# A graph network's second propagation step rewritten: Y0 and W in one loop from h on chip, the first norm inside the bodies, the support product behind them

## The chip, the cores and the metric

One core of a Trainium2 chip runs the whole kernel in one launch. The metric is the device time of that launch in microseconds, lower is better. TensorE has the matmuls, VectorE (DVE) and ScalarE (ACT) work on both memories, GpSimd (POOL) on SBUF, and SP issues most DMAs. PSUM holds what TensorE writes; everything else lies in SBUF or DRAM.

## The reference, cut to what matters

Four graph layers with a norm ahead of each and a residual around each; the change lies in the first layer's second step and what follows it up to the second layer's first product.

```
h  = relu(layernorm(x))                      # x: 2048 x 512
R  = (S + I) / row sums                      # S = adj, 2048 x 2048
Xf, Xa, Z = h, h, 0
for s in (0, 1):
    A  = softmax of the largest logits of Xa W1 W2 (Xa W3)^T that hold 0.9 of the mass, per row
    Xf = R @ Xf
    Xa = A @ Xa
    Z  = Z + Xf @ U1[s] + Xa @ U2[s]
y  = h + Z
x1 = x + layernorm(y) * gamma + beta         # the first norm
h2 = relu(layernorm(x1))
x2 = x1 + adj @ (h2 @ weight) + bias         # h2 @ weight: the support product
...
```

## The kernel before, in words

The rows are cut into 16 tiles of 128 (T = 16, G = 8 pairs). Every matrix that TensorE multiplies is split into two float16 parts, high and low, and each product is three matmuls (helper product, lines 166 to 174): high x high, high x low, low x high. The stages run one after the other: stage_head (h, queries and keys of step 0), stage_first (step 0), stage_second (step 1), stage_finish (first norm, h2, support product), stage_layer1 (second layer), stage_near (the last two layers, short forms). Between most stages stands stage_done (line 91): semaphores are cleared and all engines meet at a barrier. Each engine runs its own instruction list in order; semaphores join them.

**stage_second** (line 1873). Step 1 is rewritten with products taken out of the sums: W = Xa U21, Y0 = h + Xa U20 and B1 (from stage_first) give y = Y0 + R B1 (rows, "r") + A W ("a"). It begins with a load of xt, the turned Xa, in four chunks of 1 MB from DRAM (SP, line 1933), and with queries and keys of all tiles (queries, weighed). Then:

- TensorE makes logits of tiles 0 to 3 with W of two tiles behind each (values, line 1985), W of the other tiles, and Y0 of 16 tiles (begin_y, line 1992), for which h comes back tile by tile from DRAM (m.nat[H1]; lines 1942 and 1949, a store in stage_head at 1306). ScalarE copies each from PSUM (2117, 2122), VectorE makes W's low part (2231). Four PSUM banks go round. Y0 goes to DRAM and comes back.
- Eight bodies, p = 1 to 8, each for the tiles t = 2p-2 and t + 1 (TensorE, lines 2079 to 2096): turn_e transposes e of a tile (2027), rows multiplies a panel of the adjacency with B1 in quarters, leave_rest subtracts the high part (2035), logits of the tiles two pairs ahead (2014, 2015), attend multiplies the turned e with W. ScalarE splits e (2128, 2133), takes exponentials (963) and probe passes; VectorE finds maxima (1133), cuts, sorts and adds.
- Search (line 929) finds the threshold that holds 0.9 of a row's mass. For a pair p: guess on GpSimd (986 to 1024, some 30 tiny operations, each waiting for the one before), two probe passes of ScalarE over e (Relu and Sign with sums, 2144 and 2147), newton on GpSimd after each (1048 on), leave_room (1100 to 1127). Then VectorE: cut_below (1146), gather_top (1152), sort_top (eight rounds, 1170 and 1175), settle, cut_e (1226), which lets turn_e of that pair go (TensorE waits for sel.cut). In the old order probe(p+1, second) and probe(p+2, first) stand in body p of ScalarE, and the first stands at the end, behind two exponentials; VectorE takes the maximum of q = 2(p+2) before its sort. Only one PSUM area holds logits, so logits of a tile wait for the exponential of the tile before.
- y goes to DRAM after add_r and add_a (2238, 2244).

**stage_finish** (line 2301) loads y and x per tile, takes y's mean and variance on VectorE, the inverse root on GpSimd (2413), the norm on ScalarE (2430), gamma and beta on GpSimd (2414, 2420), x1 and its norm, relu (2437), split (2441, 2424), TensorE's transposes and the support product (2451, 2391), in a staggered loop over tiles. sup and x1 stay on chip for stage_layer1, which follows without a barrier of stage_done.

## Time and profile before

| what | value |
|---|---|
| median of 3 runs | 1730.4 us (1729.33 to 1732.52) |
| the profiled execution, its own time | 1733.82 us |
| its span, first to last instruction | 1732.0 us |
| mean granted TensorE clock | 0.935 |
| busy: PE, DVE, ACT, POOL | 1453.3, 1159.6, 644.7, 576.3 us |
| bytes read from and written to HBM | 146.25 and 62.00 MB |

The profile is one execution. Busy time of an engine is the union of its instructions; a timeline row gives start, duration and operation, and in square brackets the idle time of the engine before it and what ended that. A granted clock of 1 is 2.4 GHz, half is 1.2 GHz. The rows that the prediction uses stand in a section below.

### The profile page before, as it was taken

What the parts mean: (1) busy time and instruction counts of PE and PEld (TensorE: products, weight loads), DVE (VectorE), ACT (ScalarE), POOL (GpSimd) and SP (SyncE); (2) the same over time, 40 slices, a digit from 0 to 9 for tenths busy, and PEclk for the clock granted to TensorE, in tenths of its full rate; (3) what the DMA queues carried; (4) which work ended last, traced back from release to release, by engine and by line L of the source; (5) the groups of instructions that cost most, each with busy time, mean ns of one, the idle gap of its engine ahead of it and who ended that gap; (6) DMA issues with size and microseconds to landing.
All of it is one profiled execution on the core that took longest, in us unless ns stands there. A gap on an engine that the chain in (4) does not pass through costs nothing. (4 is left out here: it accounts for less than half of the span.)

```text
span 1732.0 us, 22552 instructions
## 1 busy us (share of the span) xinstructions
PE 1453.3 (84%) x7547; PEld 724.1 (42%) x7547; DVE 1159.6 (67%) x3041; ACT 644.7 (37%) x916; POOL 576.3 (33%) x1286
## 2 busy tenths in 40 slices
PE   5887769999999968887669999999545799996596
PEld 3543235444455433333324444444222344443364
DVE  4664688888889515555748988993166367667594
ACT  4643424434343215626265445511044222222132
POOL 2322413322233001604434543500077332221771
PEclk9999879999999989998879999999869999998798
DMA  4754444355433061140111111221331255451662
GB/s 167 266 184 145 158 170 163 120 174 176 146 135 110 25 250 55 61 146 25 37 37 63 47 43 68 74 73 49 113 118 61 83 180 185 174 201 65 199 221 75
DMA packets 67552, 209.79 MB, mean 121 GB/s; under 512 B 8418, under 2 KB 8418, under 8 KB 54372
## 3 DMA queue, kind: packets, MB, share of 16 engines
q1 hardware_dynamic: 53316, 176.28, 29.5%
q10 hardware_dynamic: 10272, 19.01, 2.9%
q0 software_dynamic: 3840, 12.98, 2.6%
q8 instruction: 61, 1.00, 0.2%
q14 instruction: 63, 0.52, 0.1%
HBM read 146.25 MB, written 62.00 MB: 120 GB/s over the span
## 5 line engine op out<-in xcount | busy, mean ns | idle before, releaser
L1133 DVE TENSOR_REDUCE p_table<-p_logits 128x1 f32<-128x2048 f32 x32 | 73.2, 2286 | 79.8 <-PE p_logits L2015 69.7
L1152 DVE MAX8 p_cand<-p_below 128x8 f32<-128x64 f32 (+1 forms) x832 | 121.6, 225 | 2.9
L986 POOL TENSOR_SCALAR p_table<-p_table 128x2 f32<-128x2 f32 x16 | 8.0, 502 | 313.6 <-ACT p_e L963 229.7
L171 PE MATMUL l_o<-sup,late_panel 128*128 128x512 f16 x256 | 97.0, 379 | 1.7 <-PEq L2323 1.7
L171 PE MATMUL p_out_a<-xa,p_et 128*128 128x512 f16 x256 | 97.0, 379 | 1.6 <-ACT p_a L1719 1.6
L171 PE MATMUL p_out_r<-p_xb,p_panel 128*128 128x512 f16 x256 | 97.8, 382 | 0.0
L172 PE MATMUL p_out_r<-p_xb,p_panel 128*128 128x512 f16 x256 | 97.8, 382 | 0.0
L173 PE MATMUL p_out_r<-p_xb,p_panel 128*128 128x512 f16 x256 | 97.6, 381 | 0.0
L171 PE MATMUL p_out_r<-xv,panel 128*128 128x512 f16 x256 | 97.4, 380 | 0.0
L172 PE MATMUL p_out_r<-xv,panel 128*128 128x512 f16 x256 | 97.3, 380 | 0.0
L173 PE MATMUL p_out_r<-xv,panel 128*128 128x512 f16 x256 | 97.1, 379 | 0.0
L173 PE MATMUL p_out_a<-p_xw,p_room 128*128 128x512 f16 x256 | 97.0, 379 | 0.0
L172 PE MATMUL p_out_a<-xa,p_et 128*128 128x512 f16 x256 | 97.0, 379 | 0.0
L173 PE MATMUL p_out_a<-xa,p_et 128*128 128x512 f16 x256 | 97.0, 379 | 0.0
L171 PE MATMUL p_out_a<-p_xw,p_room 128*128 128x512 f16 x256 | 97.0, 379 | 0.0
L172 PE MATMUL p_out_a<-p_xw,p_room 128*128 128x512 f16 x256 | 97.0, 379 | 0.0
L173 PE MATMUL l_o<-sup,late_panel 128*128 128x512 f16 x256 | 97.0, 379 | 0.0
L172 PE MATMUL l_o<-sup,late_panel 128*128 128x512 f16 x256 | 97.0, 379 | 0.0
L2144 ACT ACTIVATE p_unused<-p_room,p_table 128x2048 f16<-128x2048 f32 x32 | 64.2, 2007 | 56.3 <-POOL p_table L1024 55.8
L1048 POOL TENSOR_SCALAR p_table<-p_table 128x2 f32<-128x2 f32 x16 | 13.4, 839 | 188.5 <-ACT p_unused L2147 188.3
L963 ACT ACTIVATE p_e<-p_logits,p_table 128x2048 f32<-128x2048 f32 x16 | 31.5, 1967 | 118.6 <-DVE p_table L1138 118.6
L1170 DVE MAX8 p_top<-p_cand 128x8 f32<-128x256 f32 (+1 forms) x208 | 70.3, 379 | 6.5
(398 smaller groups left out, 3828.1 us busy)
## 6 DMA issues: line engine op xcount, KB each, us to landing
raw_panel<-in_adj_panels SPq DMA_DIRECT2D x16, 1024.0 KB, 6.5
first_row<-in_adj SPq DMA_DIRECT2D x16, 1024.0 KB, 6.8
panels<-panel SPq DMA_DIRECT2D x16, 1024.0 KB, 9.1
p_panel<-panels SPq DMA_DIRECT2D x16, 1024.0 KB, 4.9
late_panel<-panels SPq DMA_DIRECT2D x16, 1024.0 KB, 5.2
n_adj_row<-in_adj SPq DMA_DIRECT2D x8, 1024.0 KB, 5.8
y<-p_u SPq DMA_DIRECT2D x32, 256.0 KB, 2.0
near<-in_adj SPq DMA_DIRECT2D x8, 1024.0 KB, 8.1
```

The source lines that it names most:

```text
L171: pe.matmul(out, ah, bh, start=start and i == 0, stop=False)
L172: pe.matmul(out, ah, bl, start=False, stop=False)
L173: last = pe.matmul(out, al, bh, start=False, stop=stop and i == n - 1)
L963: act.activation(self.e[:, t % (2 * self.E)], self.ps_l[:, :], ACT.Exp, bias=self.val["neg_max"][:, par, b:b + 1], scale=L, accum_out=self ...
L986: pool.tensor_scalar(v["goal"], v["total"], P_TOP, None, ALU.mult)
L1048: pool.tensor_scalar(v["count"], v["sign"], 0.5, N / 2, ALU.mult, ALU.add).then_inc(self.guessing, 1)
L1133: dve.tensor_reduce(self.val["row_max"][:, par, b:b + 1], self.ps_l[:, :], AX.X, ALU.max)
L1152: dve.max(self.cand[:, b, g], self.below[:, b, g * self.width:min(N, (g + 1) * self.width)])
L1170: dve.max(self.top[:, b, eight], self.cand[:, b].rearrange("p g k -> p (g k)"))
L2144: act.activation(unused[:, :], source, ACT.Relu, bias=bias, scale=1.0, accum_out=sel.val["over"][:, p % 3, b:b + 1]).then_inc(sel.probed, 1)
```

## The change

All stages of the fast path share one area m.room of 8 x 2048 floats per partition and one pair of panels; xa (h, split) stays on chip from stage_head through stage_second. stage_head no longer stores h to DRAM, and its buffers are parts of the area. stage_first loads chunks 0 and 1 of xt at its end. In stage_second Y0 and W of a tile are made one after the other, W over h's place; pair 0 is searched and cut beside them, and both probe passes of pair 1. In body p ScalarE's order is e copies, squares of the two tiles of the pair before (for the first norm's variance), first probe pass of pair p+1, norms, exponential of q, second pass, exponential of q+1. VectorE takes two sort rounds before the maximum of q; add_a also sums y. GpSimd makes the norm's scale and shift, and x1 = norm * gamma + (x + beta). x1 of tiles 0 to 9 goes to DRAM and comes back when e's place is free; that of 10 to 15 goes to its place at once. stage_finish is gone; behind the bodies stand relu, transposes and support product for the tiles in the order 8 to 13, 0 to 7, 14, 15. stage_done now follows it. stage_layer1 reads x1, sup and panel from their new places; stage_near uses the area for four buffers.

```diff
 # stage_head, SP
-                    if t < T:
-                        sp.wait_ge(low, t + 1)
-                        sp.dma_start(m.nat[H1][t], xa[:, t]).then_inc(nat_stored, 16)
 # stage_first, SP
+                sp.wait_ge(row_summed, T)
+                for c in range(2):
+                    for b in range(2):
+                        sp.wait_ge(turned_stored[b], 32 * (c + 1))
+                    sp.dma_start(m.xt[:, 4 * c:4 * c + 4]
...
 # stage_second, SP (in the bodies)
+                    if p > 1:
+                        sp.wait_ge(x1_made, l + 2)
+                        if l < direct:
+                            for i in range(2):
+                                sp.dma_start(m.x1[l + i], y[:, (l + i) % 4]).then_inc(x1_stored, 16)
+                        load_x(l + 2)
+                        load_x(l + 3)
...
 # stage_second, TensorE
-                    wait(pe, w_low, min(T, T + t - 3))
-                    wait(pe, y0_made, t - 3)
-                    pe.wait_ge(h_loaded[b], 16 * (t // 2 + 1))
-                    pe.matmul(bank(t), m.ident_sw[:, :], h[:, b, 0], start=True, stop=False)
...
+                    wait(pe, y0_made, t - 1)
+                    pe.matmul(bank(2 * t), m.ident_sw[:, :], m.xa[:, t, 0], start=True, stop=False)
...
-                for t in range(4):
-                    logits_of(t)
-                    values(2 * t)
-                    values(2 * t + 1)
-                for t in range(8, T):
+                for t in range(T):
+                    if t < 4:
+                        logits_of(t)
+                    if t == 5:
+                        logits_of(4)
+                    if t == 8:
+                        logits_of(5)
+                    begin_y(t)
                     values(t)
...
+                for i in range(T + 1):
+                    if i < T:
+                        turn_h2(i)
+                    if i:
+                        support(i - 1)
 # ScalarE, one body
+                    if p > 1:
+                        square(l)
+                        square(l + 1)
+                    probe(p + 1, 0, 0)
+                    probe(p + 1, 0, 1)
+                    if p > 1:
+                        norm(l)
+                        norm(l + 1)
                     if q < T:
                         sel.exponential(act, q)
+                    probe(p + 1, 1, 0)
+                    probe(p + 1, 1, 1)
+                    if q < T:
                         sel.exponential(act, q + 1)
 # GpSimd, one body
+                    if p > 1:
+                        center(two(l))
+                        shift_x(l)
+                        shift_x(l + 1)
+                        spread(two(l))
                     sel.newton(pool, p + 1, 0)
+                    if p > 1:
+                        dress(l)
+                        dress(l + 1)
                     sel.newton(pool, p + 1, 1)
 # GpSimd, dress: two operations on 128 x 512
+                    step(pool.tensor_tensor(y[:, t % 4], y[:, t % 4], gamma, ALU.mult))
+                    pool.tensor_tensor(x1_at(m, t) if t >= direct else y[:, t % 4], y[:, t % 4], x[:, t % 2], ALU.add).then_inc(x1_made, 1)
 # VectorE, beside Y0 and W
+                sel.peak(dve, 5)
+                sel.cut_below(dve, 0)
+                values(8)
+                sel.gather_top(dve, 0)
+                values(9)
+                sel.gather_top(dve, 1)
+                values(10)
+                sel.sort_begin(dve, 0)
+                sel.sort_rounds(dve, 0, 2)
+                values(11)
...
+                sel.settle(dve, 0)
+                values(14)
+                sel.cut_e(dve, 0, 0)
+                sel.cut_e(dve, 0, 1)
 # ScalarE, the tail
+                for i in range(4):
+                    relu(i)
+                square(T - 2)
+                norm(T - 2)
+                for i in range(T + 1):
+                    if i < T:
+                        turn_copy(i)
+                        relu(i + 4)
+                    if i == 0:
+                        square(T - 1)
+                    if i == 1:
+                        norm(T - 1)
+                    if i:
+                        high_s(i - 1)
```

## Rows read from the trace of the kernel before

**Rows 1.** Stages: from:to, length, PE, PEld, DVE, ACT, POOL busy, clock, DMA share, GB/s.

```profile
659.70:794.30 134.60, 108.26 (x464) 45.56 (x464) 68.33 (x190) 62.89 (x76) 41.46 (x172) 0.92 0.21 67
...
794.30:1237.60 443.30, 406.16 (x1968) 197.27 (x1968) 327.09 (x1122) 184.64 (x244) 150.25 (x517) 0.96 0.14 51
...
1237.60:1370.00 132.40, 62.42 (x320) 28.77 (x320) 69.26 (x193) 52.01 (x80) 80.32 (x80) 0.79 0.28 94
```

**Rows 2.** Timeline at the seam of stage_first and stage_second, ScalarE's, SP's, TensorE's.

```profile
617.59 0.34 ACTq L1731 DMA_DIRECT2D turned<-p_turned  x1
...
620.77 4.84 SPq L1933 DMA_DIRECT2D p_room<-turned  x4
...
629.39 0.61 PE L171 MATMUL p_logits<-p_room,w 128*128 128x512 f16 x1 [12.50 <-DMA p_room<-turned]
```

**Rows 3.** TensorE's groups in the W and Y0 stretch: busy, mean ns, idle before.

```profile
L2014 PE MATMUL p_logits<-k_high,qw 128*128 128x512 f16 x24 | 11.1, 461 | 14.7 <-ACT p_room L963 9.7 <-DVE qw L2220 5.0
...
L1999 PE MATMUL p_out_r<-p_u,ident_sw 128*128 128x512 f16 x8 | 3.0, 379 | 6.1 <-DMA p_u<-nat 6.1
...
L1999 PE MATMUL p_out_a<-p_u,ident_sw 128*128 128x512 f16 x8 | 3.0, 377 | 4.9 <-DMA p_u<-nat 4.9
```

**Rows 4.** Timeline: VectorE's cut of pair 0, and TensorE's first transposes of e.

```profile
716.46 2.35 DVE L1146 SCALAR_TENSOR_TENSOR p_below<-p_room,p_table 128x2048 f32<-128x2048 f32 x1 [3.25 <-POOL p_table L1127]
...
753.41 2.35 DVE L1226 SCALAR_TENSOR_TENSOR p_room<-p_below,check,p_room 128x2048 f32<-128x2048 f32 x1
...
794.34 3.65 PE L2027 MATMUL p_logits<-ident,p_room 128*128 128x128 f32 x16 [5.46 <-ACT p_room L963]
```

**Rows 5.** Timeline in body 2: ScalarE's probe pass of pair 3, TensorE's next matmul.

```profile
872.32 2.00 ACT L2144 ACTIVATE p_unused<-p_room,p_table 128x2048 f16<-128x2048 f32 x1 [26.54 <-POOL p_table L1024]
...
881.31 2.07 PE L2035 MATMUL p_logits<-p_room,minus_ident 128*128 128x512 f16 x4 [28.24 <-ACT p_room L2128]
```

**Rows 6.** Bodies 1, 3 and 7, from turn_e to turn_e; columns as in rows 1.

```profile
794.34:848.08 53.74, 52.91 (x252) 26.64 (x252) 44.40 (x158) 29.04 (x36) 16.80 (x50) 0.97 0.07 25
...
931.24:984.88 53.64, 51.89 (x252) 24.93 (x252) 48.09 (x163) 28.64 (x37) 25.02 (x86) 1.00 0.17 60
...
1142.35:1189.87 47.52, 47.52 (x237) 23.51 (x236) 40.19 (x154) 8.21 (x16) 0.00 (x0) 1.00 0.19 67
```

**Rows 7.** Timeline in body 3: VectorE's maximum, ScalarE's pass, GpSimd's steps.

```profile
951.21 2.29 DVE L1133 TENSOR_REDUCE p_table<-p_logits 128x1 f32<-128x2048 f32 x1 [2.99 <-PE p_logits L2015]
...
948.16 2.04 ACT L2144 ACTIVATE p_unused<-p_room,p_table 128x2048 f16<-128x2048 f32 x1
...
929.00 2.22 POOL L926 TENSOR_SCALAR p_table<-p_table 128x2 int32<-128x2 f32 x1
...
956.82 0.19 POOL L1048 TENSOR_SCALAR p_table<-p_table 128x2 f32<-128x2 f32 x1 [12.94 <-ACT p_unused L2147]
...
967.67 0.19 POOL L1127 TENSOR_TENSOR p_table<-p_table 128x2 f32<-128x2 f32 x1
```

**Rows 8.** stage_finish: TensorE's timeline, one tile's turn, groups, VectorE's timeline.

```profile
1264.65 1.03 PE L182 MATMUL o_bank<-ident,o_split 128*128 128x128 f16 x8 [27.09 <-POOL o_split L2424]
...
1338.85 0.62 PE L182 MATMUL o_bank<-ident,o_split 128*128 128x128 f16 x8 [3.50 <-POOL o_split L2424]
...
1328.70:1335.40 6.70, 3.21 (x20) 1.54 (x20) 4.31 (x13) 3.21 (x5) 5.08 (x6) 1.00 0.19 71
...
L2420 POOL TENSOR_TENSOR x1s<-o_y,o_gamma 128x512 f32<-128x512 f32 x16 | 20.2, 1263 | 8.1 <-ACT o_y L2430 8.1
...
L2430 ACT ACTIVATE o_y<-o_y,o_parts 128x512 f32<-128x512 f32 x16 | 13.0, 813 | 81.1 <-DVE o_parts L2373 81.1
...
1251.35 0.97 DVE L2373 SCALAR_TENSOR_TENSOR o_parts<-o_moments,o_parts 128x1 f32<-128x1 f32 x1
...
1256.65 0.16 DVE L2373 SCALAR_TENSOR_TENSOR o_parts<-o_moments,o_parts 128x1 f32<-128x1 f32 x1
```

**Rows 9.** Timeline of TensorE at the start of stage_layer1.

```profile
1370.04 0.38 PE L171 MATMUL l_o<-sup,late_panel 128*128 128x512 f16 x1 [1.68 <-PEq L2323]
```

More of the change, by code:

```diff
@@ L1166, in sort_top, with sort_rounds @@
         dve.tensor_tensor(self.prefix[:, :, 0], self.m.check[:, 0, self.s, pair], v["goal"], ALU.subtract)
-        for r in range(self.M // 8):
+    def sort_rounds(self, dve, first, last):
+        for r in range(first, last):
             eight = slice(8 * r, 8 * r + 8)
@@ L1966, in _ @@
+                sp.wait_ge(a_ready, T)
+                for i in range(4, 8):
+                    load_x1(i)
+                sp.wait_ge(x1_stored, 16 * direct)
+                sp.wait_ge(late_panel, 32)
             @block.tensor
@@ L2062, in rows, with turn_h2, support @@
                         last.then_inc(r_ready, 1)
+                def turn_h2(i):
+                    if i == 0:
+                        pe.wait_ge(e_low, 4 * T)
+                    pe.wait_ge(h2_low, i + 1)
+                    wait(pe, turn_read, i - 1)
+                    transposes(pe, m, turn_bank(i).bitcast(F16), split[:, i % 4]).then_inc(turn_ready, 1)
+                def support(i):
+                    if i == 0:
+                        pe.wait_ge(w_loaded, 32)
+                    pe.wait_ge(turn_read, i + 1)
+                    wait(pe, s_low, i - 1)
+                    pairs = [((turned[:, i % 2, 0, c], turned[:, i % 2, 1, c]), (w_late[0][:, c], w_late[1][:, c])) for c in range(DC)]
+                    product(pe, s_bank(i), pairs).then_inc(s_ready, 1)
                 queries(0)
@@ L2172, in _ @@
-                probe(1, 0)
-                for t in range(T):
+                probe(0, 1, 0)
+                begin_y(5)
+                values(5)
+                probe(0, 1, 1)
+                sel.exponential(act, 4)
+                begin_y(6)
+                values(6)
+                probe(1, 0, 0)
+                begin_y(7)
+                values(7)
+                probe(1, 0, 1)
+                sel.exponential(act, 5)
+                for t in (8, 9):
+                    begin_y(t)
+                    values(t)
@@ L2206, in _ @@
                         sel.guess(pool, p + 2)
+                center(two(T - 4))
+                shift_x(T - 4)
+                shift_x(T - 3)
+                roots(0, 4)
+                spread(two(T - 4))
+                dress(T - 4)
+                dress(T - 3)
+                low_h2(0)
+                low_h2(1)
+                roots(4, 2)
+                low_h2(2)
+                low_h2(3)
+                shift_x(T - 2)
+                shift_x(T - 1)
+                center(slice(T - 2, T - 1))
+                spread(slice(T - 2, T - 1))
+                dress(T - 2)
+                roots(6, 4)
+                center(slice(T - 1, T))
+                low_h2(4)
+                spread(slice(T - 1, T))
+                low_h2(5)
+                dress(T - 1)
+                low_h2(6)
+                roots(10, 4)
+                for i in range(7, 10):
+                    low_h2(i)
+                roots(14, 2)
+                for i in range(10, T):
+                    low_h2(i)
             @block.vector
@@ new lines, in _ @@
+                add_a(T - 3)
+                for i in range(4):
+                    moments_of(i)
+                scales(0, 4)
+                add_r(T - 2)
+                moments_of(4)
+                moments_of(5)
+                scales(4, 2)
+                dve.drain()
+                add_a(T - 2)
+                for i in range(6, 10):
+                    moments_of(i)
+                scales(6, 4)
+                add_r(T - 1)
+                dve.drain()
+                add_a(T - 1)
@@ L2464, in stage_layer1 @@
+                for i in range(T):
+                    low_s(i)
+                    if i < 5:
+                        moments_of(10 + i)
+                    if i == 4:
+                        scales(10, 4)
+                    if i == 5:
+                        moments_of(15)
+                    if i == 7:
+                        scales(14, 2)
 def stage_layer1(nc, m, a):
```

598 lines of the change are left out of this document (294 added, 304 removed).

## The prediction

> **What bounds the kernel now.** I first cut the span into its stages and read the busy time of each engine there [rows 1]. The stages around the change stand out: in the 134.6 us in which W and Y0 are made TensorE is busy for 108.3, in the eight bodies for 406.2 of 443.3, in stage_finish for 62.4 of 132.4. Elsewhere the change leaves its order alone. So the question is what TensorE waits for in these three stretches, and in the seam before them. I took the timeline of TensorE and read its idle time from what ended it.
>
> The seam: the last transfer of stage_first is issued at 617.59, the first load of stage_second at 620.77, and TensorE starts at 629.39, when that load has landed: 12.50 us idle [rows 2]. In the W and Y0 stretch it waits 6.1 + 4.9 us for the tiles of h from DRAM, and 9.7 us for an exponential that ScalarE can't make yet [rows 3]; the search of pair 0 has long ended on VectorE (the cut begins at 753.41), but the first transposes come at 794.34, after another 5.46 us of waiting, and at half clock [rows 4]. In body 2 it waits 28.24 us: ScalarE sits in a probe pass of pair 3, whose threshold GpSimd hasn't guessed, 26.54 us, with the e copies of that body behind it [rows 5]. After that bodies take 53.6 us with 51.9 of TensorE, and those without logits 47.5 [rows 6]. VectorE is close behind: in a body of 53.6 us its only wait is 2.99 us for logits [rows 7], so it is at about 50.7 with its drains. In stage_finish the first transposes come 27.09 us after the last attend, then every 6.70 us one tile with 3.21 us of TensorE, each time after 3.5 us of waiting for the chain over the other three engines [rows 8].
>
> **The change part by part.** The sum is made against the profiled execution, 1733.8 us (span 1732.0), which lies 3.4 above the median of 1730.4.
>
> *Head and stage_first.* 16 stores of h with their waits leave SP's queue; two 1 MB loads of xt join it at the end of stage_first, behind the last row sum and ahead of the last two stores of B1, which wait for VectorE anyway. TensorE's order is the same and SP is not what it waits for there: nothing, and up to 2 us either way. The shared area renames buffers: nothing, since barriers part the stages.
>
> *Start of stage_second.* Queries 0 and 1 find xt on chip, so TensorE starts at the barrier, 620.8, not at 629.4: -8.6. Chunks 2 and 3 are now the first loads and need about what chunks 0 and 1 took, 8.6 and 14 us; TensorE needs them after two queries, which at the half clock of a cold start take some 14 us. Bounds: 0 (the wait moves to query 2) and -8.6. I take -8.6.
>
> *W and Y0 together.* Work per tile is unchanged: 26 matmuls of 512 columns, 0.216 us each (12 of them and 0.62 of transposes make the 3.21 of [rows 8]), 5.6 us; 16 tiles and six logits of 1.7 make 100, plus 2.5 for a start at half clock: 102.7. No load of h is left. The stretch now also holds the whole search and cut of pair 0 on VectorE, and this ends later. Before, its cut started 56.8 us after the first logits (659.7 to 716.46) [rows 1, 4]. Now the second probe pass stands behind Y0 and W of tile 5, and VectorE first does lows to tile 7 and the maximum of logits 5: TensorE has eight tiles and six logits done after some 57 us, the copies stand behind half a probe pass, 59, the low and the maximum take 4: 63. From cut_below to the end of the first cut_e is 39.3 us [rows 4], with seven lows of 0.75 between: 107.7. So 107.7 against 134.6: -26.9. Bounds: 102.7 (VectorE never late) and 116 (a full probe pass of 8.4 more in front).
>
> *The bodies.* Both probe passes of a pair now lie in the body before its cut, and pair 1 has both in the prologue, so the 28.24 us of [rows 5] and the half clock after it go. Body 1: 51.2 of TensorE (52.9 less 1.7 of slow start) [rows 6], again after a short wait: 53. Bodies 2 to 5: 51.2, up to 0.8 for the handover from cut_e, and some 0.7 because the exponential of q now stands behind squares, one probe pass and norms: the e copies end 16.9 us after the body's start (948.16 less 931.24), 16.3 with no pass in front; squares 2.2; four passes of 2.04 and a read, 8.4 [rows 7]; norms 1.6; exponential 2.1; it ends at 30.6, and TensorE wants it at 30.3, behind logits (20.0) and the 48 matmuls of an attend. 52.3 each. VectorE gets two sort rounds ahead of the maximum, which fills its 2.99 us wait; it gains two accumulator reads: 51. Bodies 6 and 7 48.2, body 8 47.7 [rows 6]. Sum 406.3 against 443.3: -37.0. What hides the first norm: ScalarE is busy 28.6 of a body's 53.6, GpSimd 25.0 [rows 6], and the norm adds some 4 and 9. What is queued behind it matters more: the second probe pass needs newton of the first, and the dress operations stand between the two newtons on GpSimd. From body start: 16.3 + 2.2 + 8.4 + newton 4 + passes 8.4 + newton and leave_room 10.9 [rows 7] = 50.2; VectorE's next cut_below falls due at 55. Five us of slack. SP gets stores and loads of x1 and loads of x in each body, at a DMA share of 0.14 [rows 1]: nothing.
>
> *The tail.* The first norm is gone, four tiles of h2 are ready before the last attend ends, and the chain per tile is transposes, copy, product, high, low. TensorE alone: 3.21 a tile; the old chain with all norms: 6.70 [rows 8]. ScalarE's 3.21 us a tile lose the norm's 0.81, GpSimd's 5.08 all but one subtraction; so I take 3.5, near TensorE's end: 56. Plus 0.6 for the first transposes, 2.5 for the last tile's norm that stands in ScalarE's queue, and the stage's end: 1.68 as before [rows 9] and a stage_done, which at the seam before took under 1.1 [rows 2]. Together 61.7 against 132.4: -70.7. Bounds: 16 x 3.21 (-75) and 16 x 6.70 (-19).
>
> Sum: 8.6 + 26.9 + 37.0 + 70.7 = 143.2; 1733.8 - 143.2 = 1590.6; less 3.4: **1587**. stage_layer1 starts so much earlier and is otherwise the same.
>
> **The rivals.** *Port.* A GpSimd operation of two numbers takes 2.22 us at 929.00, while VectorE runs its 2048-wide operations on two SBUF tensors, and 0.19 at 956.82 [rows 7]; the other way a VectorE operation of one number takes 0.97 at 1251.35 beside a 1.26 us GpSimd one, and 0.16 when alone [rows 8]. The bodies get six GpSimd operations of 1.26. If each stops VectorE, six bodies get longer by up to 7.6, less the 2 us that VectorE has over: at 4 to 7 each, 24 to 42: 1611 to 1629. Against it: they fall beside sort rounds, during which GpSimd's steps keep their 0.19. The Trainium skill (SBUF — State Buffer, SBUF: two separate sides) says that GpSimd and VectorE operations with two SBUF inputs share a port pair under an exclusive lock, and that the one that comes second blocks for the whole instruction; by it all six would cost, and both pairs of rows agree with it.
>
> *The tail keeps the old pace.* If the hops between engines, not the norms, make the 6.70, the tail is 51 longer: 1638. Against it: ScalarE's 2.4 a tile are less than TensorE's 3.21, and h2 runs four tiles ahead.
>
> *The wait moves.* Another pair's guess comes late by the 28 us of [rows 5], for instance where GpSimd gets a guess done only after the next body's probes are due: 1615. In that sense the change wouldn't do what it says.
>
> *Slower than before.* The search chain on GpSimd is 53 dependent steps from first probe to leave_room. If the port holds each for 2.2 us, as at 929.00, through all of VectorE's sorting, the search ends some 100 us later; a pair's search and its cut share two bodies, so each of seven bodies grows by about 50: 1587 + 350 = 1937. It decides from bodies of 71 us (143 / 8 over 53). The steps at 0.19 between 956.82 and 967.67, in the middle of VectorE's sort, speak against it [rows 7].
>
> **How the numbers follow.** My forecast, 1572 to 1605: 0.59. Port: 0.18. Moved wait: 0.08. Old pace in the tail: 0.07. Faster than 1572 (the stretch at 102.7, the tail at 3.21, 11 us): 0.04. Slower: 0.04. The range 1572 to 1638 takes in the first three, and part of the fourth. About 0.2% is what a measurement of this kernel can tell from no change. All but the last case are far beyond it: faster 0.95, same 0.01, slower 0.04.
>
> **What would show it.** TensorE's first matmul of stage_second some 4 us after the last of stage_first; no wait for h; the first transposes of e about 108 us after the first logits; eight bodies with no wait over 3 us, 52 to 53 us each; transposes of h2 right after the last attend, one tile each 3.2 to 4 us; the first product of layer 1 near 1227. It is wrong in the bodies if VectorE's cut_below waits for GpSimd or its operations stretch, in the stretch before if cut_e of pair 0 ends much after 108, in the tail if TensorE waits over 1 us per tile.

## The result and the profile after

The changed kernel takes 1569.5 us (median; 1567.12 to 1571.41), the kernel before 1731.5 beside it: a ratio of 0.906, 95% interval 0.9036 to 0.9084. The forecast was 1587, its range 1572 to 1638. So the change is faster, as forecast, by 162 us and not by 143, and 2.5 us beyond the range.

The profiled execution of after took 1567.12 us (span 1565.3), 2.4 under its median; that of before 1733.8, 2.4 above its own. Between the two profiles lie 166.7 us. First come the stages, read as in [rows 1]: start of the second stage up to the first logits, W and Y0, eight bodies, tail (length, busy time of TensorE, its weight load, VectorE, ScalarE, GpSimd, granted clock, DMA share, GB/s).

```profile
617.75:647.09 29.34, 24.13 (x105) 10.36 (x106) 13.09 (x24) 10.33 (x14) 0.06 (x1) 0.91 0.88 323
647.09:751.90 104.81, 102.35 (x465) 45.73 (x465) 65.17 (x187) 62.18 (x76) 48.56 (x200) 0.98 0.12 43
751.90:1151.91 400.01, 398.20 (x1968) 195.66 (x1969) 345.76 (x1176) 213.76 (x297) 228.59 (x581) 1.00 0.23 80
1151.91:1206.22 54.31, 49.34 (x321) 25.91 (x320) 17.90 (x40) 34.16 (x59) 19.30 (x21) 1.00 0.06 20
```

W and Y0 take 104.8 us where [rows 1] show 134.6, the bodies 400.0 for 443.3, the tail 54.3 for 132.4. TensorE is busy for 102.4, 398.2 and 49.3 us of them: it has little left to wait for, and the granted clock is 0.98 or 1.00 where it was 0.92, 0.96 and 0.79. All its waits over 0.4 us from the seam to the first layer stand in its timeline, but for the 5.0 us before the first logits that [rows 3] have too (the bracket is the idle time and what ended it; the one at 883.25 comes in four bodies, at 0.45 or 0.46):

```profile
617.75 0.58 PE L171 MATMUL p_logits<-room,w 128*128 128x512 f16 x1 [3.92 <-PEq L96]
...
751.90 1.97 PE L2101 MATMUL p_logits<-ident,room 128*128 128x128 f32 x16 [2.46 <-DVE room L1228]
...
883.25 0.39 PE L2088 MATMUL p_logits<-k_high,qw 128*128 128x512 f16 x1 [0.46 <-ACT room L963]
...
1172.92 0.38 PE L171 MATMUL p_logits<-k_high,p_below 128*128 128x512 f16 x1 [1.14 <-DVE room L2516]
...
1177.04 0.38 PE L171 MATMUL p_logits<-k_high,p_below 128*128 128x512 f16 x1 [0.92 <-DVE room L2516]
...
1206.22 0.38 PE L171 MATMUL l_o<-room,panel 128*128 128x512 f16 x1 [2.59 <-PEq L96]
```

The seam is 3.92 us, for 12.50 in [rows 2], ended by the barrier (TensorE's sequencer), not by a load. No wait for h is left, none for a probe pass. The first cut_e is waited for 2.46 us, the exponential of q + 1 0.46, the low part of the support product twice for about one, the end 2.59, for 1.68 in [rows 9].

Bodies 1, 3 and 7, same columns, against [rows 6]:

```profile
751.90:802.93 51.03, 51.03 (x253) 25.13 (x254) 48.15 (x163) 28.99 (x36) 15.92 (x62) 1.00 0.26 99
854.53:906.13 51.60, 51.15 (x253) 25.04 (x252) 48.81 (x167) 31.80 (x42) 36.20 (x99) 1.00 0.21 72
1056.86:1104.38 47.52, 47.52 (x237) 23.52 (x236) 40.69 (x157) 11.36 (x22) 13.34 (x29) 1.00 0.19 67
```

51.0, 51.6 and 47.5 us. In body 3, VectorE's busy 48.8 and TensorE's 51.2 stand close together, and VectorE's timeline shows how close it is (its first line is the start of pair 0's cut, in the stretch before):

```profile
708.07 2.35 DVE L1146 SCALAR_TENSOR_TENSOR p_below<-room,p_table 128x2048 f32<-128x2048 f32 x1
...
856.13 2.35 DVE L1146 SCALAR_TENSOR_TENSOR p_below<-room,p_table 128x2048 f32<-128x2048 f32 x1 [0.33 <-POOL p_table L1127]
...
874.40 2.29 DVE L1133 TENSOR_REDUCE p_table<-p_logits 128x1 f32<-128x2048 f32 x1
...
901.22 2.35 DVE L1228 SCALAR_TENSOR_TENSOR room<-p_below,check,room 128x2048 f32<-128x2048 f32 x1
```

From one cut_below to the next VectorE waits 0.33 us, for the search. The maximum at 874.40 no longer waits for logits, as it did for 2.99 us in [rows 7]. The first cut_e ends at 903.6; the transposes that want it start at 906.13. GpSimd's timeline from the end of body 2 to the end of the search in body 3:

```profile
850.40 2.25 POOL L1117 TENSOR_TENSOR p_table<-p_table 128x2 f32<-128x2 f32 x1
...
867.61 2.62 POOL L2383 TENSOR_TENSOR p_u<-p_u 128x512 f32<-128x512 f32 x2
...
883.59 1.27 POOL L2387 TENSOR_TENSOR p_u<-p_u,p_u 128x512 f32<-128x512 f32 x1
...
892.35 0.21 POOL L1048 TENSOR_SCALAR p_table<-p_table 128x2 f32<-128x2 f32 x1 [2.27 <-ACT p_unused L2245]
...
899.07 0.21 POOL L1101 TENSOR_SCALAR p_table<-p_table 128x2 f32<-128x2 f32 x1
...
901.85 1.77 POOL L1117 TENSOR_TENSOR p_table<-p_table 128x2 f32<-128x2 f32 x1
903.71 2.21 POOL L1119 TENSOR_SCALAR p_table<-p_table 128x2 f32<-128x2 f32 x1
...
906.87 0.20 POOL L1127 TENSOR_TENSOR p_table<-p_table 128x2 f32<-128x2 f32 x1
```

A step of two numbers takes 2.25 at 850.40, beside cut_e, and 0.21 at 899.07; shift_x and dress run at 1.3 us each, beside gather_top and sort rounds, and VectorE's operations there have their old durations (32 maxima of 64 in 4.15 us with shift_x and without). The search does pay: its second newton and leave_room begin at 892.35 and end at 907.07, 14.7 us later, of which the two steps beside cut_e take 4.0 us instead of 0.4. The search of pair 4 is over 52.5 us after the body's start, and VectorE's next cut_below, due at 906.78, starts at 907.10: of the five us of slack that the prediction gave this chain nothing is left, though TensorE doesn't feel it here.

### The profile page after: what moved, and what is told of

Same layout as the page of the kernel before. It is cut to its first block and busy times, and to the rows that moved or that the text cites. A ratio compares the mean times of both kernels' runs of the same rounds, so it can differ in the third digit from the quotient of the medians.

```text
span 1565.3 us, 22397 instructions
## 1 busy us (share of the span) xinstructions
PE 1421.2 (91%) x7547; PEld 718.4 (46%) x7547; DVE 1124.5 (72%) x2939; ACT 655.3 (42%) x948; POOL 599.7 (38%) x1320
## 5 line engine op out<-in xcount | busy, mean ns | idle before, releaser
L171 PE MATMUL p_out_a<-xa,room 128*128 128x512 f16 x512 | 194.1, 379 | 1.6 <-ACT p_a L1728 1.6
L172 PE MATMUL p_out_a<-xa,room 128*128 128x512 f16 x512 | 194.0, 379 | 0.0
L173 PE MATMUL p_out_a<-xa,room 128*128 128x512 f16 x512 | 194.0, 379 | 0.0
L963 ACT ACTIVATE room<-p_logits,p_table 128x2048 f32<-128x2048 f32 x32 | 62.8, 1961 | 138.8 <-DVE p_table L1138 138.8
L986 POOL TENSOR_SCALAR p_table<-p_table 128x2 f32<-128x2 f32 x16 | 12.2, 759 | 276.2 <-ACT room L963 275.6
L171 PE MATMUL l_o<-room,panel 128*128 128x512 f16 x256 | 97.0, 379 | 2.6 <-PEq L96 2.6
L171 PE MATMUL p_out_r<-p_xb,panel 128*128 128x512 f16 x256 | 97.0, 379 | 0.0
L172 PE MATMUL p_out_r<-p_xb,panel 128*128 128x512 f16 x256 | 97.0, 379 | 0.0
L173 PE MATMUL p_out_r<-p_xb,panel 128*128 128x512 f16 x256 | 97.0, 379 | 0.0
L173 PE MATMUL l_o<-room,panel 128*128 128x512 f16 x256 | 97.0, 379 | 0.0
L172 PE MATMUL l_o<-room,panel 128*128 128x512 f16 x256 | 97.0, 379 | 0.0
L2226 ACT CAST room<-p_logits 128x512 f16<-128x512 f32 x64 | 32.9, 599 | 115.4 <-PE p_logits L2101 115.4
L1146 DVE SCALAR_TENSOR_TENSOR p_below<-room,p_table 128x2048 f32<-128x2048 f32 x32 | 73.9, 2346 | 7.1 <-POOL p_table L1127 6.9
L171 PEld LDWEIGHTS p_out_a<-xa,room 128*128 128x128 f16 x512 | 50.1, 98 | 62.6 <-ACT p_a L1728 2.5
L173 PEld LDWEIGHTS p_out_a<-xa,room 128*128 128x128 f16 x512 | 50.1, 98 | 60.4
L172 PEld LDWEIGHTS p_out_a<-xa,room 128*128 128x128 f16 x512 | 50.1, 98 | 60.1
```

Source lines behind the costliest of these rows:

```text
L171: pe.matmul(out, ah, bh, start=start and i == 0, stop=False)
L172: pe.matmul(out, ah, bl, start=False, stop=False)
L173: last = pe.matmul(out, al, bh, start=False, stop=stop and i == n - 1)
L963: act.activation(self.e[:, t % (2 * self.E)], self.ps_l[:, :], ACT.Exp, bias=self.val["neg_max"][:, par, b:b + 1], scale=L, accum_out=self ...
L986: pool.tensor_scalar(v["goal"], v["total"], P_TOP, None, ALU.mult)
L1146: dve.scalar_tensor_tensor(out=self.below[:, b], in0=self.e[:, i], scalar=self.val["t"][:, par, b:b + 1], in1=self.e[:, i], op0=ALU.is_lt, ...
```

## The experiments

**E1, the seam alone.** Chunks 0 and 1 of xt are loaded at the start of the second stage again.

```diff
-                for c in range(2):
-                    for b in range(2):
-                        sp.wait_ge(turned_stored[b], 32 * (c + 1))
-                    sp.dma_start(m.xt[:, 4 * c:4 * c + 4].rearrange("p t k n -> p t (k n)"),
-                                 m.turned[XA1, 4 * c:4 * c + 4].rearrange("t p n -> p t n")).then_inc(xt_loaded, 16)
...
-                load_xt(2)
-                load_xt(3)
+                for c in range(4):
+                    load_xt(c)
```

> One part undone: chunks 0 and 1 of xt are again loaded at the start of the second stage, ahead of chunks 2 and 3, no longer at the end of the first. Theory (the seam is the loads' landing time, and nothing else of it is hidden): TensorE's idle time at the seam goes from 3.92 us back to about 12.5, and the kernel takes 8.6 to 9.6 us more than the changed one (1569.5), 1578 to 1579. Rival (the seam is set by barriers and by the half clock of a cold TensorE, the loads hide under it): at most 3 us more, 1570 to 1573.

1579.5 us (1574.9 to 1582.9), 10 more. TensorE's first matmul of the stage:

```profile
627.35 0.61 PE L171 MATMUL p_logits<-room,w 128*128 128x512 f16 x1 [11.99 <-DMA room<-turned]
```

11.99 us of idle time, ended by the load: 8.1 more than 3.92. The stretch of the queries behind it is 1.1 longer (30.44 for 29.34), all of it busy time of TensorE (25.23 for 24.13) at a lower granted clock (0.89 for 0.91). The theory holds; the rival, 3 us at most, falls.

**E2, the order of the maximum.**

```diff
-                    sel.sort_rounds(dve, 0, 2)
                     if q < T:
                         sel.peak(dve, q)
-                    sel.sort_rounds(dve, 2, 8)
+                    sel.sort_rounds(dve, 0, 8)
```

> In the bodies VectorE takes the maximum of logits q ahead of all sort rounds again, not after two of them. Theory (TensorE sets the pace of the bodies; VectorE's cut_e ends some 2.5 us before the transposes that want it): VectorE waits 1.6 us for the logits in five bodies, TensorE waits for nothing new, 0 to 1 us more in all, 1569.5 to 1570.5. Rival (VectorE, at 51.0 of a body's 51.6 us, is as good as the bound, and the two rounds ahead of the maximum are what brought 53.6 down to 51.6): 1.6 us more in each of five bodies, 8 us more, 1577.

1570.9 us (1570.4 to 1572.8), and the eight bodies 400.15 us in the profile against 400.02. The timelines of VectorE, its maximum and its first cut_e in body 3, and of TensorE, the transposes behind them:

```profile
873.41 2.29 DVE L1133 TENSOR_REDUCE p_table<-p_logits 128x1 f32<-128x2048 f32 x1 [0.92 <-PE p_logits L2089]
...
903.77 2.35 DVE L1228 SCALAR_TENSOR_TENSOR room<-p_below,check,room 128x2048 f32<-128x2048 f32 x1
```

```profile
907.07 1.91 PE L2101 MATMUL p_logits<-ident,room 128*128 128x128 f32 x16
```

The wait for logits is back, at 0.92 and not at the 1.6 expected; cut_e ends at 906.1 and the transposes start at 907.07, with nothing to wait for. So the two rounds ahead of the maximum bought nothing here: they only make VectorE's lead at this place larger (2.6 us, here 1.0). What made the bodies of before 53.6 us must have been something else; E11 shows it.

**E3, the port.**

```diff
                     sel.newton(pool, p + 1, 0)
-                    if p > 1:
-                        dress(l)
-                        dress(l + 1)
                     sel.newton(pool, p + 1, 1)
                     sel.leave_room(pool, p + 1)
+                    if p > 1:
+                        dress(l)
+                        dress(l + 1)
```

> GpSimd's four 128x512 operations of two dress calls move from between the two newtons of a search, where VectorE sorts, to behind leave_room, where VectorE has cut_below of a 128x2048 tile (2.35 us each, two operands in SBUF). Port theory: they and cut_below hold each other up; cut_below or the wait before it gets 2.5 to 5 us longer in six bodies, 5 to 19 us more in all, 1575 to 1589, with operations in the trace that are longer than 2.35 or 1.27 us. Theory without a port: all durations stay, and what is left is that the next guess is 5 us later, of which 4 are slack before the probe that needs it: 0 to 5 us more, 1569.5 to 1575.

1585.1 us (1581.8 to 1586.8), 15.6 more; the bodies take 412.9 for 400.0. The timelines of VectorE, its two cut_below at the start of body 4, and of GpSimd, its dress operations there:

```profile
910.33 3.33 DVE L1146 SCALAR_TENSOR_TENSOR p_below<-room,p_table 128x2048 f32<-128x2048 f32 x1 [0.62 <-POOL p_table L1127]
...
913.59 3.34 DVE L1146 SCALAR_TENSOR_TENSOR p_below<-room,p_table 128x2048 f32<-128x2048 f32 x1
```

```profile
910.25 1.26 POOL L2387 TENSOR_TENSOR p_u<-p_u,p_u 128x512 f32<-128x512 f32 x1
911.59 3.19 POOL L2388 TENSOR_TENSOR p_u<-p_u,p_u 128x512 f32<-128x512 f32 x1
914.74 3.31 POOL L2387 TENSOR_TENSOR p_u<-p_u,p_u 128x512 f32<-128x512 f32 x1
918.13 1.26 POOL L2388 TENSOR_TENSOR p_u<-p_u,p_u 128x512 f32<-128x512 f32 x1
```

Each side stretches, and the rows fit into one another. The first GpSimd operation starts at 910.25; cut_below, 0.08 later, takes 3.33 instead of 2.35, 0.98 more, most of what was left of the 1.26. The second GpSimd operation, at 911.59, takes 3.19, to 1.1 us past the end of the first cut_below; the second cut_below takes 3.34; the third GpSimd operation 3.31. The fourth, beside gather_top, takes 1.26 again. The durations are those of operations that take turns and share nothing. The Trainium skill (SBUF — State Buffer, SBUF: two separate sides) says that the pair of ports is an exclusive lock and that "the other fully blocks"; the traces agree with it, here and for the small steps at 850.40. The port is real, then, and what the change does about it is to have GpSimd's large operations beside VectorE's sort. The 2.0 us a body, in five bodies, are not all of the 12.9, though. The later guess also holds up center, which stands behind it in GpSimd's queue, and so ScalarE's squares and passes and the exponential behind them; ScalarE's and TensorE's timelines in body 3:

```profile
872.70 0.72 ACT L2252 ACTIVATE p_unused<-p_u,p_ln_mean 128x512 f16<-128x512 f32 x1 [3.14 <-POOL p_ln_mean L2369]
```

```profile
886.50 0.40 PE L2088 MATMUL p_logits<-k_high,qw 128*128 128x512 f16 x1 [3.69 <-ACT room L963]
```

How the 12.9 us divide between the lock and the queue was not separated.

**E4, a third of the tail's product left out** (low part of h2 times high part of the weight).

```diff
-                    product(pe, s_bank(i), pairs).then_inc(s_ready, 1)
+                    for c in range(DC):
+                        pe.matmul(s_bank(i), turned[:, i % 2, 0, c], w_late[0][:, c], start=c == 0, stop=False)
+                        last = pe.matmul(s_bank(i), turned[:, i % 2, 0, c], w_late[1][:, c], start=False, stop=c == DC - 1)
+                    last.then_inc(s_ready, 1)
```

> A third of the support product's matmuls is left out (low part of h2 times high part of the weight): 64 of 192, 13.8 us of TensorE. Theory (TensorE's 3.21 us a tile are what the tail takes; ScalarE with 2.34 us a tile is next, and it also waits twice for scales): the tail goes from 54.3 to between 41 and 46, 1556 to 1561. Rival (the pace comes from the hops between engines, which only happen to be near 3.21): 0 to 3 us less, 1566 to 1569.5.

1565.5 us (1561.0 to 1567.1), 4 less; the tail 48.2 us for 54.3. Its window (columns as above), and, from TensorE's timeline, the three largest waits between its tiles:

```profile
1148.91:1197.14 48.23, 38.43 (x257) 20.21 (x256) 17.91 (x40) 33.94 (x59) 19.28 (x21) 0.96 0.07 23
```

```profile
1156.47 0.38 PE L2156 MATMUL p_logits<-k_high,p_below 128*128 128x512 f16 x1 [1.37 <-DVE room L2518]
...
1166.77 0.62 PE L182 MATMUL p_logits<-ident,p_below 128*128 128x128 f16 x8 [1.40 <-POOL p_below L2399]
...
1169.63 0.38 PE L2156 MATMUL p_logits<-k_high,p_below 128*128 128x512 f16 x1 [2.25 <-DVE room L2518]
```

13.8 us of TensorE are gone, 6.1 came out: more than the rival gave in the tail, less than the theory. Some 1.6 of the difference are the clock: TensorE is busy for 38.4 us here, at a granted clock of 0.96, and for 36.8 in E10, with the same matmuls at 1.00. The waits lead to one place. In the changed kernel, ScalarE stands at 1170.09 before a tile of h2, and GpSimd before the roots of four tiles (two timelines):

```profile
1170.09 0.81 ACT L2266 ACTIVATE p_below<-room,p_h_shift,p_h_scale 128x512 f32<-128x512 f32 x1 [3.72 <-POOL p_below L2397]
```

```profile
1167.84 1.03 POOL L2393 TENSOR_TENSOR p_h_root<-p_h_var,minus_half 128x4 f32<-128x4 f32 x1 [5.78 <-DVE p_h_var L2504]
```

ScalarE waits 3.72 us for a buffer of h2, whose subtraction on GpSimd is queued behind roots that wait 5.78 for VectorE's variances. In the changed kernel that costs TensorE the 1.14 and 0.92 us; in a shorter tail, more. E10 tests this.

**E10, the same tail, with the roots moved.** The product as in E4, and:

```diff
-                low_h2(6)
-                roots(10, 4)
-                for i in range(7, 10):
+                for i in range(6, 9):
                     low_h2(i)
-                roots(14, 2)
-                for i in range(10, T):
+                roots(10, 4)
+                for i in range(9, 12):
                     low_h2(i)
+                roots(14, 2)
+                for i in range(12, T):
+                    low_h2(i)
...
-                    if i == 4:
+                    if i == 3:
                         scales(10, 4)
```

> The tail with a third of its matmuls left out (as in e4: low part of h2 times high part of the weight, 13.8 us of TensorE) and with GpSimd's roots behind two more subtractions. Theory (what kept that tail at 48.2 us was ScalarE's wait of 3.7 us for a buffer of h2 whose low part stands behind the roots on GpSimd, and two smaller ones of this kind; without them engines at 2.34 to 2.35 us a tile set it): the tail takes 40 to 43 us, 12 to 14 less than the 54.3 of the changed kernel. Rival (a chain over the engines of some 2.8 us a tile sets it): it stays at 46 to 48.

1560.3 us (1555.6 to 1561.5); the tail:

```profile
1153.63:1196.77 43.14, 36.81 (x258) 19.74 (x256) 18.86 (x40) 33.73 (x59) 19.37 (x21) 1.00 0.08 25
```

43.1 us, 11.2 below the 54.3 of the whole product, just past the slow end of what the theory gave (40 to 43); the rival's 46 to 48 falls. 36.8 us are TensorE's, 2.3 a tile, ScalarE is busy for 33.7, and the largest wait in ScalarE's timeline behind the first tiles is down to 1.59:

```profile
1171.72 0.81 ACT L2268 ACTIVATE p_below<-room,p_h_shift,p_h_scale 128x512 f32<-128x512 f32 x1 [1.59 <-DVE p_h_shift L2514]
```

So the hops between engines, which were the rival for the tail, have room down to 2.7 us a tile at least, all waits counted. At 3.08 a tile (49.3 over 16) TensorE is the tail.

**E9 and E13, both orders mended in the whole kernel.** The roots as in E10, and on VectorE:

```diff
                 sel.settle(dve, 0)
-                values(14)
                 sel.cut_e(dve, 0, 0)
+                values(14)
                 sel.cut_e(dve, 0, 1)
```

> The changed kernel with two orders mended: VectorE does cut_e of tile 0 ahead of the low part of W's tile 14, and in the tail GpSimd's roots for h2's tiles 10 to 13 and 14 to 15 each stand behind two more subtractions, VectorE's scales of tiles 10 to 13 right behind their moments. Theory (TensorE's waits of 2.46 us before the first transposes, and of 1.14 and 0.92 in the tail, are all that these orders cost): the first gets 0.7 shorter, the others go, 2 to 2.8 us less, 1567. Rival (the waits come back behind the next operation, since VectorE's chain in the stretch and ScalarE's in the tail are as long as TensorE's): 0 to 1 us less.

> The kernel with both orders mended (e9) beside the changed one on one chip. Theory (3 us of TensorE's waits are gone and come back nowhere): 2 to 4 us below e12, near the bound of what five rounds can tell. Rival (variation alone): the medians stand either way within 1 us.

> The changed kernel once more, for its time on the chip of the next run and a second profile: 1567 to 1572, with TensorE's waits of 2.46 us before the transposes of e and of 1.1 and 0.9 in the tail, and the head's last matmul between 158 and 163.

E9 takes 1567.5 us (1564.8 to 1572.1), 2.0 below the changed kernel's first median. On one chip, E13 takes 1568.1 (1565.2 to 1569.4) and the changed kernel (E12) 1569.9 (1566.0 to 1574.3). TensorE at the end of the W and Y0 stretch of E13:

```profile
751.84 1.97 PE L2101 MATMUL p_logits<-ident,room 128*128 128x128 f32 x16 [1.88 <-DVE room L1228]
```

1.88 for the 2.45 of E12, and the tails are 51.9 for 54.3: in the trace 3.0 us are gone, twice alike, and come back nowhere in the second stage. E13's median is 1.8 below E12's, but the runs overlap: in the time, the gain is not resolved. Against the kernel before, E13 stands at 0.9085 (0.907 to 0.910), E12 at 0.9094 (0.9073 to 0.9114).

**E5, one pass back in its old place.**

```diff
-                probe(1, 1, 0)
                 begin_y(10)
                 values(10)
-                probe(1, 1, 1)
...
+                    if p == 1:
+                        probe(1, 1, 0)
+                        probe(1, 1, 1)
                     probe(p + 1, 0, 0)
```

> Only the second probe pass of pair 1 leaves the stretch in which W and Y0 are made and goes into body 1, behind its e copies, as it stood before; all other passes keep their new places. Theory (a pair's search has to be over when its body begins, since VectorE has no time over in a body to catch up): cut_below of pair 1 then comes some 34 us late (17 for the e copies, 8.4 for the passes, 7 for newton, 4 for leave_room, less 2), and body 2 and all behind it 30 to 35 us later, 1600 to 1605. Rival (the wait of 28 us in body 2 of the kernel before came from elsewhere, from the late maximum of logits 4 and 5 behind the first cut): the late pass costs its own 8.4 us on ScalarE and no more, up to 1578.

1601.0 us (two runs, 1600.8 and 1601.3), 31.5 more. The timelines of VectorE, cut_below of pair 1, and of TensorE in body 1:

```profile
786.44 2.35 DVE L1146 SCALAR_TENSOR_TENSOR p_below<-room,p_table 128x2048 f32<-128x2048 f32 x1 [31.73 <-POOL p_table L1127]
```

```profile
809.26 0.61 PE L2088 MATMUL p_logits<-k_high,qw 128*128 128x512 f16 x1 [29.32 <-ACT room L963]
```

One pass of 8.4 us of ScalarE, one body too late, costs VectorE 31.73 us and TensorE 29.32, and nothing of it is caught up: the seven bodies after it take what they take in the changed kernel. This is the size of the 28.24 of [rows 5], made with the other kernel's order for one pair. The theory holds, and the rival (8.4) falls.

**E7, less TensorE in the bodies.** In half of the row product the low part of the panel times the high part of B is left out.

```diff
-                    last = product(pe, ps_r[:, b], pairs, start=False, stop=quarter == 3)
+                    if quarter < 2:
+                        for (ah, al), (bh, bl) in pairs:
+                            pe.matmul(ps_r[:, b], ah, bh, start=False, stop=False)
+                            last = pe.matmul(ps_r[:, b], ah, bl, start=False, stop=False)
+                    else:
+                        last = product(pe, ps_r[:, b], pairs, start=False, stop=quarter == 3)
```

> In the bodies a third of the matmuls of two of the four quarters of the row products is left out (low part of the panel times high part of B): 8 of 96 per tile pair in each quarter's sum, 16 of 0.216 us a body, 3.46 us of TensorE a body, 27.7 in eight. Theory (TensorE sets the bodies at 51.6, VectorE is next at 51.0 and some 2.5 us ahead): the three bodies without logits and the first gain 3.46 each as far as VectorE allows, the other four only 0.6 each and the lead once, 13 to 18 us less, 1552 to 1557, and TensorE then waits for cut_e. First rival (VectorE has several us over, as TensorE's forecast alone would have it): 26 to 28 us less, 1542 to 1544. Second rival (VectorE already sets all bodies): 10 us less or under, 1559 or more.

1561.8 us (1558.8 to 1565.6), 8 less; the bodies 391.4 us, 8.6 less. The windows of bodies 3 and 8, and TensorE's timeline at the start of bodies 2 and 4:

```profile
854.89:905.49 50.60, 47.92 (x236) 23.35 (x236) 48.06 (x165) 32.02 (x42) 36.84 (x101) 1.00 0.21 74
...
1099.70:1145.52 45.82, 45.82 (x221) 22.67 (x222) 18.59 (x46) 18.40 (x33) 22.69 (x27) 0.96 0.23 81
```

```profile
804.30 3.50 PE L2101 MATMUL p_logits<-ident,room 128*128 128x128 f32 x16 [2.45 <-DVE room L1228]
...
905.49 1.97 PE L2101 MATMUL p_logits<-ident,room 128*128 128x128 f32 x16 [1.67 <-DVE room L1228]
```

Of 27.7 us of TensorE 8.6 came out, which is what the second rival gave, not the theory. Bodies 2 to 4 take 50.6 us, each with a wait for cut_e behind it, and VectorE's cut_below there waits for nothing: that is VectorE's own pace. In body 2 TensorE is 3.46 earlier and waits 2.45, so VectorE's lead there is 1.0 us. The 2.5 that I had read at body 4 is gathered: in the changed kernel the first cut_e ends 0.9 us ahead of the transposes at the start of body 2, 1.9 at body 3, 2.6 at body 4, 3.2 at body 5. So TensorE's 51.6 are the longer ones there, but by 0.6 to 1.0 only, and work taken from TensorE alone is worth no more than that in such a body. Some 1.5 us of what is missing are the clock's: behind a wait of 3.10 us body 8 begins at a lower granted clock, 0.96 over the body, and TensorE is busy there for 45.82 us where body 7, with as many matmuls at 1.00, has 44.28.

**E6, the stores of h.**

```diff
+                    if t < T:
+                        sp.wait_ge(low, t + 1)
+                        sp.dma_start(m.nat[H1][t], xa[:, t]).then_inc(nat_stored, 16)
...
+                sp.wait_ge(nat_stored, 16 * T)
```

> The changed kernel with the 16 stores of h put back into the head's queue on SP, with their waits (nobody reads what they store). Theory (the head's first loads come earlier without them, so its TensorE ends at 158.6 to 163.1 us in the profiles with the change and at 164.1 and 164.9 in two without it): the head's last matmul goes back to between 163.5 and 165.5, some 2 to 3 us more. Rival (it lies between executions, or at the buffers' new places): it stays between 158 and 163.

1573.4 us (two runs, 1573.3 and 1573.6), 3.5 above E12 on the same chip. TensorE's timeline after the head, in E6 and then in E12:

```profile
172.62 0.59 PE L1628 MATMUL p_logits<-k_high,qw 128*128 128x512 f16 x1 [7.46 <-PEq L96]
```

```profile
170.18 0.58 PE L1624 MATMUL p_logits<-k_high,qw 128*128 128x512 f16 x1 [7.46 <-PEq L96]
```

Less the wait, the head's last matmul ends at 165.16 and 162.72. In the three profiles with the stores, E6 and the two of the kernel before, it ends at 164.1, 164.9 and 165.2, in all eleven without them at 158.6 to 163.2; the means are 164.7 and 161.6. The granted clock moves that end too, but doesn't part the two groups: at 0.90 from 60 to 158 us it comes at 161.4 to 163.2 without the stores and at 164.1 and 165.2 with them, at 0.93 at 159.1 to 163.1 and at 164.9. So the stores go with some 2 to 3 us more of the head, by one profile in which nothing else was changed; the times don't resolve it, as E6's two runs lie inside the range of E12's five. How it comes about was not found. Of the 2.4 us between E6 and E12, 2.2 stand already at the head's first product (19.20 and 17.00), behind ScalarE's split of the second weight, which starts at 14.48 us in E12, when its load has landed, and at 16.67 in E6. But in the changed kernel's first profile that product comes at 18.77 without the stores, and the end of the head doesn't follow it from profile to profile.

**E11, the kernel before once more.**

> The kernel before once more, for a second profile. If what the head and stage_near gained beside the prediction (3.0 and 2.9 us) lies between two executions and not between two kernels, the head's last matmul, at 164.85 us in the first profile, and the length of stage_near, 133.67, differ from it here by 1 to 4 us; if it comes from the change, they stay within 0.5.

1730.9 us. Its head ends at 164.09, 0.8 from the first profile, between what the two cases gave; hence E6. Its stage_near takes 133.9 us, 0.2 from the first profile, which the expectation would put down to the change. The other profiles speak against that: the changed kernel itself takes 133.3 in E12, and its variants, with the same code there, 133.2 to 135.8. So the 130.8 of its first profile stands alone, and the 2.9 us lie between executions. The profile also shows what the bodies of before lost, here in body 3, ScalarE's and TensorE's timelines:

```profile
938.04 2.00 ACT L2147 ACTIVATE p_unused<-p_room,p_table 128x2048 f16<-128x2048 f32 x1
...
940.04 2.03 ACT L2128 CAST p_room<-p_logits 128x512 f16<-128x512 f32 x4
```

```profile
934.66 1.96 PE L2027 MATMUL p_logits<-ident,p_room 128*128 128x128 f32 x16 [0.84 <-DVE p_room L1226]
...
940.66 1.85 PE L2035 MATMUL p_logits<-p_room,minus_ident 128*128 128x512 f16 x4 [1.01 <-ACT p_room L2128]
```

ScalarE is in a probe pass until 940.0 and only then gets to the copies of e, whose transposes began at 934.66: TensorE waits 1.01 us for them, behind 0.84 for cut_e. These two make 53.6 out of the 51.9 that TensorE is busy in the first profile [rows 6], where they are 0.82 and 0.99. The change puts the passes behind the copies, and neither wait is left.

## Why the prediction missed: which steps held and which did not

The steps that failed are above all two terms of the sum: the tail, put at 61.7 us with 3.5 a tile, took 54.3 with 3.08 a tile, and bodies 2 to 5, put at 52.3 us, took 51.6. Most of the waiting that was allowed for there didn't come. The terms, as predicted against the profiled execution of before, and as the two profiles show them:

| step | predicted | profiles |
|---|---|---|
| head and stage_first | 0 | -3.1 |
| seam | -8.6 | -8.6 |
| queries up to the first logits | 0 | -1.0 |
| W and Y0 | -26.9 | -29.8 |
| eight bodies | -37.0 | -43.2 |
| tail | -70.7 | -78.2 |
| stage_near | 0 | -2.9 |
| sum, before rounding | -143.2 | -166.7 |

The four gains came in at their places, and each but the seam's was larger than forecast. The medians lie 162.0 us apart, 4.7 less than the profiles, each of which is 2.4 off its median. So the gain was missed by 18.8 us; against the forecast of 1587 it is 17.5, as the median of before beside it is 1.1 higher than the one that the forecast used. Of the 23.5 us between the two sums 13.7 sit in allowances that I put on top of TensorE's time, in the tail and in the bodies.

**The tail, 7.5 us.** "I take 3.5, near TensorE's end", and 2.5 for the last tile's norm in ScalarE's queue. TensorE took 3.08 us of busy time a tile (3.21 in [rows 8], where nothing overlapped a tile's transposes), and the norm hid behind the four tiles of lead: 49.3 of TensorE, 2.4 of waits, 2.6 to the end. The waits that there are have another cause than the one allowed for, the roots in GpSimd's queue: with them moved, the tail is 2.4 us shorter (E9, E13). The lower bound, 16 times 3.21, was the better estimate, and the forecast gave the tail at that pace 0.04.

**The bodies, 6.2 us.** "52.3 each" added to TensorE's 51.2 some 1.1 of "up to 0.8" for the handover from cut_e and "some 0.7" for the exponential. The handover costs nothing, as VectorE is ahead of it by 0.9 us at body 2 and by 2.6 at body 4; the exponential costs 0.46. Body 1 was taken at 53 and is 51.0, bodies 6 to 8 at 48.2 and 47.7 and are 47.5. The step that said that the maximum's place fills VectorE's wait is right in the trace and worth nothing in the time (E2). That "VectorE is close behind", 51 us, was right: E7 finds 50.6. "Five us of slack" for the search was wrong: nothing is left of them. "Newton and leave_room 10.9" took 14.7, as two of the steps fell beside cut_e, and cut_below was due 52.3 us after the body's start, not 55. It cost no time, since VectorE is ahead of TensorE there.

**W and Y0, 2.9 us.** The account, VectorE's chain and not TensorE's, was the right one: cut_below starts 61.0 us after the first logits (63 predicted), and the first cut_e ends 43.8 later (39.3 and seven lows, 44.6, predicted). The start of that chain, with its half a probe pass, was set 2 us too late, and the cut itself was 0.8 shorter.

**The head, 3.1 us, the queries, 1.0, and stage_near, 2.9.** For the head the step was "nothing, and up to 2 us either way", since SP is not what TensorE waits for. The profiles with the stores end it some 2 to 3 us later than those without (E6); by which wait stays open. The 1.0 of the queries belongs to the seam: it comes back when the loads do (E1). What stage_near gave lies between executions: luck, as far as the forecast goes.

**The rivals.** The port: the mechanism is there and costs 1 us an operation when it meets cut_below (E3); in the order of the change the six large operations meet gather_top and sort rounds, which was the argument against, and take 1.3 us each. "By it all six would cost" didn't follow from the rule that the prediction gives. The lock of the Trainium skill (SBUF — State Buffer, SBUF: two separate sides) concerns VectorE operations with two SBUF inputs, and the maxima of gather_top and of the sort read one tensor; the trace agrees, with 4.15 us for 32 maxima beside shift_x. What the port does reach in the changed kernel are short steps of the search beside cut_e, two in each of bodies 2, 3 and 5. The old pace of the tail: out (E10). The wait that moves: its price, 28, is right (E5 gives 29.3), but no search is late by more than VectorE's waits of 0.3 to 4.5 us for it, and TensorE doesn't wait for a search. Slower than before: out; the search's short steps are at 0.2 us outside the cuts.

The range ended at 1572, and its fast case held only two of the allowances, "11 us". By the bounds in the text these are 5.0 and 4.3, 9.3 us, which gives 1578, inside the range. For the bodies the working had no faster bound at all, and there 6.2 us lay.

## What to carry to other kernels

When a change removes the waits from an engine's stretch, take that engine's busy time as the forecast and an allowance only where a queue or a row names the waiting instruction; here the small allowances all erred to the same side, and together they were most of the miss. Before calling an engine the bound, look at the lead of the next one where it is smallest, at the first turn of a loop: the lead at a later turn is gathered. An engine that works 50.6 of a body's 51.6 us catches up 1 us a body, and the one that works all 51.6 nothing, so work that is late for its turn costs nearly its whole delay (31.73 us late in E5, 29.32 of them lost).

## What the runs showed of the chip that was not expected

Sixteen stores of 256 KB, waited for in E6 by no engine that computes, go with a head that ends some 2 to 3 us later; which wait carries them is open. Where GpSimd's operations of 128x512 and VectorE's of 128x2048 meet, both sides lose, not only VectorE, which alone I had priced: 1.27 became 3.19 and 3.31 us, 2.35 became 3.33 and 3.34 (E3). That a step of two numbers pays too was known from [rows 7]; that two of them would fall beside cut_e in three of the searches, at 1.77 to 2.25 us, was not.
